# Where the sums of the fourth pair of down-weight row blocks are taken

## What was changed

All four pairs take the path of the first three: in plain unit 3 VectorE adds the sums from the ring, and SyncE's queue stores them and the raw blocks. The second read of pair 3 and GpSimd's additions go. The residual of sequence 0's second half is fetched at quad 3 and its bias added in quads 6 to 9, as in the other sequences.

```diff
-FROM_RING = (0, 1, 2)
-DN_PREP = {21: ((3, 0),), 22: ((3, 1),), 23: ((3, 2),), 24: ((3, 3),), 25: ((3, 4),)}
-DN_LAST = (("DS0", 3, 4), ("DS1", 3, 1), ("DS2", 3, 2), ("DS3", 3, 3))
...
         def quarters_dn(o):
-            if o in FROM_RING:
-                return [plain_w(o, k // 2)[:, (k % 2) * 1792:(k % 2 + 1) * 1792] for k in range(4)]
-            return [accb[:, k * 1792:(k + 1) * 1792] for k in range(4)]
+            return [plain_w(o, k // 2)[:, (k % 2) * 1792:(k % 2 + 1) * 1792] for k in range(4)]
...
         def sum_dn(o, k):
-            if o in FROM_RING:
-                n = (5 * FROM_RING.index(o) + k) % 4
-                return tmpb[:, n * 2048: n * 2048 + 1792]
-            return accb[:, 7168 + k * 1792: 7168 + (k + 1) * 1792]
+            n = (5 * o + k) % 4
+            return tmpb[:, n * 2048: n * 2048 + 1792]
...
         def dn_stored(e):
             for n in range(2):
                 e.wait_ge(*at(f"DR{n}", 3))
-            for n in range(4):
-                e.wait_ge(*at(*DN_LAST[n]))
+            ring_sums_stored(e)
...
# sync_prog
-                    if plain(s, u) and u - NQ in FROM_RING:
+                    if plain(s, u):
                         dn_store_raw(u - NQ)
                         for k in range(5):
                             dn_store(u - NQ, k)
...
-                    if s == 0:
-                        for o, k in DN_PREP.get(past[1], ()) if past is not None else ():
-                            if k == 0:
-                                dn_store_raw(o)
-                            dn_store(o, k)
...
# gpsimd_prog
-            def cast_dn(o):
-                for C in range(4):
-                    g.wait_ge(*at(f"OS{C}", 0, 0))
...
-                for k in range(2):
-                    dst = accb[:, k * 3584:(k + 1) * 3584].rearrange("p (i c) -> p i c", c=1792)
-                    g.dma_start(out=dst[:, :, 0:1536], in_=src[:, k]).then_inc(*ev("RD0", o, k, 0, by=16))
-                    g.dma_start(out=dst[:, :, 1536:1792], in_=wo[:, k]).then_inc(*(ev("RD0", o, by=16) if k else ev("RD0", o, k, 1, by=16)))
...
-                        if s == 0:
-                            for o, k in DN_PREP.get(u, ()):
-                                if k == 0:
-                                    g.wait_ge(*at("RD0", o))
-                                add_dn(g, o, k)
                         g.wait_ge(*at("sil", s, hf, j, C11))
...
-                        if s == 0 and u == 20:
-                            cast_dn(3)
...
# vector_prog, down_plain
-                        if n in FROM_RING and r == 0:
+                        if r == 0:
...
# scalar_prog
-                            if s == 0 and hf == 1 and j == 9:
-                                dn_stored(a)
-                                for C in (C21, C22, C12, C11):
-                                    load_acc(s, hf, C)
-                            if j == 3 and s > 0:
+                            if j == 3 and (s > 0 or hf == 1):
...
-                            if 6 <= j < 10 and s > 0:
+                            if 6 <= j < 10 and (s > 0 or hf == 1):
                                 add_bias(s, hf, j - 6)
-                            if s == 0 and hf == 1 and j >= 10:
-                                for C in ((C21, C22), (C12, C11))[j - 10]:
-                                    add_bias(s, hf, C)
```

More of the change, by code:

```diff
@@ L233, in build_program @@
                  "max", "nm", "ex", "rec", "bn", "pv", "gs", "nw", "gn", "ln0", "ln", "nrm", "stat", "xsum", "cp", "chain", "hm", "sil", "hp", "tsum",
-                 "add", "accb", "gp", "dp", "dr", "BL"]
-        for base, n in (("LX", 8), ("LR", 2), ("XT", 2), ("WQ", 3), ("WS", 3), ("WL", 3), ("RW", 3), ("GS", 3), ("RD", 1), ("DS", 4), ("DR", 2),
+                 "add", "accb", "gp", "dr", "BL"]
+        for base, n in (("LX", 8), ("LR", 2), ("XT", 2), ("WQ", 3), ("WS", 3), ("WL", 3), ("RW", 3), ("GS", 3), ("DS", 4), ("DR", 2),
                         ("WA", 2), ("WB", 2), ("NA", 2), ("NB", 2), ("XL", 4), ("OS", 4), ("PT", 2), ("AT", 2)):
@@ L323, in quarters_dn @@
         def quarters_dn(o):
-            if o in FROM_RING:
-                return [plain_w(o, k // 2)[:, (k % 2) * 1792:(k % 2 + 1) * 1792] for k in range(4)]
-            return [accb[:, k * 1792:(k + 1) * 1792] for k in range(4)]
+            return [plain_w(o, k // 2)[:, (k % 2) * 1792:(k % 2 + 1) * 1792] for k in range(4)]
         def sum_dn(o, k):
-            if o in FROM_RING:
-                n = (5 * FROM_RING.index(o) + k) % 4
-                return tmpb[:, n * 2048: n * 2048 + 1792]
-            return accb[:, 7168 + k * 1792: 7168 + (k + 1) * 1792]
+            n = (5 * o + k) % 4
+            return tmpb[:, n * 2048: n * 2048 + 1792]
         def sem_dn(o, k):
-            return f"DS{(5 * FROM_RING.index(o) + k) % 4 if o in FROM_RING else k % 4}"
+            return f"DS{(5 * o + k) % 4}"
         def add_dn(e, o, k):
@@ L341, in add_dn @@
             a, b, op = ((a11, a12, ALU.add), (a21, a22, ALU.add), (a11, a22, ALU.add), (a21, a11, ALU.subtract), (a12, a22, ALU.subtract))[k]
-            e.tensor_tensor(sum_dn(o, k), a, b, op).then_inc(*ev("dr" if o in FROM_RING else "dp", o, k))
+            e.tensor_tensor(sum_dn(o, k), a, b, op).then_inc(*ev("dr", o, k))
         def row_ready(e, s, ti):
@@ L350, in ring_sums_stored @@
         def ring_sums_stored(e):
-            for g in range(5 * len(FROM_RING) - 4, 5 * len(FROM_RING)):
-                e.wait_ge(*at(f"DS{g % 4}", FROM_RING[g // 5], g % 5))
+            for n in range(16, 20):
+                e.wait_ge(*at(f"DS{n % 4}", n // 5, n % 5))
         def ring_stored(e, o):
@@ L401, in unit_done @@
                     q.wait_ge(*at("dn", 0, 0, u - NQ, part, 1))
-                    if u - NQ in FROM_RING:
-                        ring_stored(q, u - NQ)
+                    ring_stored(q, u - NQ)
                 else:
@@ L425, in dn_store_raw @@
                 for n, k in ((0, 0), (1, 2)):
[L426 to L429, removed]
+                    q.wait_ge(*at(f"N{'AB'[n]}{slot_of(0, NQ + o)}", o))
                     q.dma_start(out=scr_dn[5 + n][:, o * 1792:(o + 1) * 1792], in_=quarters_dn(o)[k]).then_inc(*ev(f"DR{n}", o, by=16))
             def dn_store(o, k):
-                q.wait_ge(*at("dr" if o in FROM_RING else "dp", o, k))
+                q.wait_ge(*at("dr", o, k))
                 q.dma_start(out=scr_dn[k][:, o * 1792:(o + 1) * 1792], in_=sum_dn(o, k)).then_inc(*ev(sem_dn(o, k), o, k, by=16))
@@ L583, in gpsimd_prog @@
                     cast_gu(idx + 2)
-            def cast_dn(o):
-                for C in range(4):
-                    g.wait_ge(*at(f"OS{C}", 0, 0))
-                src = w_dn[o].rearrange("p (i k c) -> p k i c", k=2, c=1536)
-                wo = w_out[o].rearrange("p (i k c) -> p k i c", k=2, c=256)
-                for k in range(2):
-                    dst = accb[:, k * 3584:(k + 1) * 3584].rearrange("p (i c) -> p i c", c=1792)
-                    g.dma_start(out=dst[:, :, 0:1536], in_=src[:, k]).then_inc(*ev("RD0", o, k, 0, by=16))
-                    g.dma_start(out=dst[:, :, 1536:1792], in_=wo[:, k]).then_inc(*(ev("RD0", o, by=16) if k else ev("RD0", o, k, 1, by=16)))
             def cast_plain(n, r):
@@ L602, in cast_plain @@
                     g.wait_ge(*at("dn", 0, 0, old - NQ, r, 1))
-                    if old - NQ in FROM_RING:
-                        ring_stored(g, old - NQ)
+                    ring_stored(g, old - NQ)
                 dst = plain_w(n, r).rearrange("p (i c) -> p i c", c=1792)
@@ L1170, in down_plain @@
                                     v.wait_ge(*at(f"N{'AB'[side]}{slot}", n))
-                                if n == FROM_RING[0]:
+                                if n == 0:
                                     v.wait_ge(*at("hp", 0, 0, NQ - 1, C22))
                             for k in ((0, 1, 2), (3, 4))[half]:
-                                g = 5 * FROM_RING.index(n) + k - 4
-                                if g >= 0:
-                                    v.wait_ge(*at(f"DS{g % 4}", FROM_RING[g // 5], g % 5))
+                                last = 5 * n + k - 4
+                                if last >= 0:
+                                    v.wait_ge(*at(f"DS{last % 4}", last // 5, last % 5))
                                 add_dn(v, n, k)
```

## The program it belongs to

```python
def reference(x, w_qkv, w_out, b_out, w_gate, w_up, w_down):
    xn = layernorm(x)                      # x: 32 x 2048 x 1024
    q, k, v = split(xn @ w_qkv.T, 3)       # inner size 512, causal, one head
    attn = softmax(causal(q @ k.T * 512 ** -0.5)) @ v @ w_out.T + b_out
    wg, wu, wd = (w_int * (1 / 127) for w_int in (w_gate, w_up, w_down))   # hidden 3072, int32
    ffn = (silu(xn @ wg.T) * (xn @ wu.T)) @ wd.T
    return x + attn + ffn
```

## Where the time went without the edit

| what | value |
|---|---|
| time, median of 3 (lowest to highest) | 2589.91 us (2589.02 to 2590.94) |
| the profiled execution: its time, its span | 2570.95 us, 2569.4 us (core 5) |
| spans of the eight cores, 0 to 7 | 2557.3, 2565.6, 2550.3, 2562.9, 2553.3, 2569.4, 2567.0, 2546.8 us |
| TensorE busy, core 5 | 2464.4 us, 96% |
| VectorE, ScalarE, GpSimd busy | 58%, 30%, 25% |
| moved by DMA | 473.43 MB, 184 GB/s |
| granted clock, core 5: whole span; 500 to 550 us | 0.990; 0.84 |
| PE waits of 425 to 780 us for `scr_gu`: core 5, core 7 | 13.9 us, 5.6 us |

### One profiled run, no edit

How to read it: one execution, slowest core, us unless ns; L and a number is a source line. 1 busy time by engine, 2 the same in 40 slices (tenths; PEclk the granted TensorE clock), 3 DMA queues, 4 the chain that set the end, 5 groups by cost and what they waited for, 6 DMA issues and landing times.

```text
span 2569.4 us, 36525 instructions; the slowest of 8 cores (2546.8 to 2569.4 us)
## 1 busy us (share of the span) xinstructions
PE 2464.4 (96%) x11689; PEld 1129.0 (44%) x11689; DVE 1482.8 (58%) x1794; ACT 778.1 (30%) x1164; POOL 645.5 (25%) x1164
## 2 busy tenths in 40 slices
PE   4798999979999999999999999999999999999999
PEld 2354444434444444444444444444444444444444
DVE  4635654346734366766754357767773436676675
ACT  3442242313224324124414323214522432401320
POOL 1882635232311012223311011223330101101110
PEclk9899999989999999999999999999999999999999
DMA  9887789776553554577573355568665356455544
GB/s 230 196 201 161 229 246 252 194 195 236 176 165 75 138 201 161 187 242 253 176 232 89 90 155 204 167 213 291 180 207 157 71 131 213 155 166 212 208 153 164
DMA packets 219257, 473.43 MB, mean 184 GB/s; under 512 B 138816, under 2 KB 147520, under 8 KB 196928
## 3 DMA queue, kind: packets, MB, share of 16 engines
q1 hardware_dynamic: 188096, 369.64, 46.5%
q10 hardware_dynamic: 15120, 76.55, 8.9%
q0 software_dynamic: 15856, 24.91, 7.2%
HBM read 392.43 MB, written 71.57 MB: 181 GB/s over the span
## 4 chain that ended last, share of the span: by engine, by line
PE 88%; DVE 4%; DMA 3%; issue 2%; ACT 2%; POOL 1%; ACTq 0%; DVEq 0%; POOLq 0%; SPq 0%
PE psP L774 24%; PE psS L774 18%; PE psP L873 11%; PE psS L873 10%; PE psP L726 8%; PE psS L694 4%; PE psP L733 4%; PE psP L705 3%; PE psP L902 2%; PE psS L902 1%; DMA acc<-w_out 1%; PE psS L705 1%; DVE tmp L1056 1%; DMA wr<-scr_dn 1%; DVE mx L1012 1%
## 5 line engine op out<-in xcount | busy, mean ns | idle before, releaser
L1056 DVE SCALAR_TENSOR_TENSOR tmp<-psP,tmp 128x1024 f32<-128x1024 f32 x288 | 352.7, 1225 | 358.7 <-PE psP L774 333.1
L774 PE MATMUL psS<-xs,wr 128*128 128x512 bf16 x2304 | 528.6, 379 | 5.4 <-ACT h L1239 5.4
L774 PE MATMUL psP<-xn,wr 128*128 128x512 bf16 x1536 | 367.9, 383 | 21.3 <-DMA wr<-scr_gu 13.9
L647 POOL TENSOR_TENSOR h<-tmp,sil 128x512 bf16<-128x512 f32 x96 | 111.0, 1156 | 1095.7 <-ACT sil L1274 1095.7
L1056 DVE SCALAR_TENSOR_TENSOR tmp<-psS,tmp 128x1024 f32<-128x1024 f32 x288 | 351.0, 1219 | 47.7 <-PE psS L774 45.0
L774 PE MATMUL psP<-xs,wr 128*128 128x512 bf16 x1536 | 364.0, 380 | 2.0 <-DVE xs L945 1.5
L774 PEld LDWEIGHTS psS<-xs,wr 128*128 128x128 bf16 x2304 | 225.2, 98 | 277.9 <-issue 6.8
L774 PEld LDWEIGHTS psP<-xn,wr 128*128 128x128 bf16 x1536 | 150.8, 98 | 205.9 <-issue 28.3
L774 PEld LDWEIGHTS psP<-xs,wr 128*128 128x128 bf16 x1536 | 150.7, 98 | 185.4 <-issue 6.1
L726 PE MATMUL psP<-xn,h 128*128 128x512 bf16 x1024 | 228.5, 382 | 2.3 <-ACT xn L1222 2.3
L1012 DVE TENSOR_REDUCE mx<-psS 128x1 f32<-128x128 f32 (+7 forms) x64 | 82.6, 1290 | 250.1 <-PE psS L696 250.1
(11 more groups left out here) (135 smaller groups left out, 2633.2 us busy)
## 6 DMA issues: line engine op xcount, KB each, us to landing
wr<-scr_gu SPq DMA_DIRECT2D x96, 1024.0 KB, 6.2
wr<-scr_dn SPq DMA_DIRECT2D x98, 896.0 KB, 4.9
wr<-scr_gu SPq DMA_DIRECT2D x96, 768.0 KB, 5.6
acc<-x_t ACTq DMA_DIRECT2D x32, 1024.0 KB, 11.8
out<-acc SPq DMA_DIRECT2D x30, 1024.0 KB, 8.3
xst<-x_in ACTq DMA_DIRECT2D x50, 512.0 KB, 5.6
h<-scr_qkv ACTq DMA_DIRECT2D x9, 1024.0 KB, 12.7
xs<-w_gu POOLq DMA_DIRECT2D x30, 256.0 KB, 7.7
```

Of the source, the lines that this page charges most:

```text
L647: g.tensor_tensor(hpart(0, j), t3[:, 512:1024], sil[:, 0:512], ALU.mult).then_inc(*ev("hp", s, hf, j, C11))
L774: m = t.matmul(ps[:, mat * 512:(mat + 1) * 512], wr[:, w0: w0 + 128], mov, start=(start and dc == 0), stop=(dc == 3), skip_group_check=not ...
L1056: v.scalar_tensor_tensor(dst, ps, sign * DEQ, other, ALU.mult, op).then_inc(*ev("chain", s, hf, j, key))
```

## Forecast, written ahead of the run

TensorE, busy 96% of the span, was taken to bound the kernel. Savings of 9.0 + 6.1 + 2 x 1.7 + 3.0 = 21.5 us plus about 2 us of ScalarE work made 23 us: 2567 us, range 2558 to 2580.

## Measured

New time over old: 0.9943, so faster.

| | before | after |
|---|---|---|
| time, median (lowest) | 2590.99 us (2581.51) | 2578.4 us (2562.95) |
| ratio, with its 95% interval | | 0.9943 [0.992, 0.9967] |
| profiled execution: time, span of the slowest core | 2570.95, 2569.4 us | 2571.16, 2569.6 us |
| mean over the cores: start of the first quad | 210.6 us | 229.3 us |
| mean: the 12 quads of sequence 0's second half | 167.6 us | 152.3 us |

The change made the kernel faster by 0.57%, some 15 us where 23 were forecast. The 2578.4 us lie inside the forecast range of 2558 to 2580, close to its upper end.

The account below looks back on a forecast made before the run.

Parts of the forecast that it names:

- What bounds it: Whole span: TensorE sets the end, busy 96%; in sequence 0's second half it waits mostly for what the fourth pair brings.
- GpSimd's standing: Quad 4: TensorE waits 6.1 us for a product GpSimd held up, then 1.7 us of slow matmuls; both go.
- The re-read's load on the transfers: Quad 3: the 3.6 MB read shares transfers with its weights; a 9.0 us wait and 1.7 us of slow matmuls go.
- The late residual: Quads 10 and 11: moving residual and bias work earlier saves a 3.0 us wait and about 2 us of ScalarE work.
- The added sums and stores: Fourth plain unit: five VectorE additions of about 1.1 us and seven stores cost nothing, VectorE idling 5.35 us per group.
- The weight wait at quad 2: Sequence 0's second half: the shorter of two gate/up weight waits, behind 4 MB of output stores, stays.
- The rival: The 4 MB residual at quad 3 delays three quads' weights by 9.0 + 1.7 us each, 32 us: 2599 us; slower 0.05.

Follow-up runs that it names:

- the repeat: The changed kernel run once more without edit, on another chip, beside the kernel before: ratio 0.9958 [0.9939, 0.9978], six executions of 2549.49 to 2563.27 us.

## Looking back

### Why the kernel became faster, and by less than forecast

The main cause is that the fourth pair of down-weight row blocks is no longer read a second time during the second half of sequence 0. That read cost TensorE twice: 7.4 us by its transfers, which delayed the weights that TensorE works with, and 7.6 us through GpSimd, which stood on it and then held up a product. On the average core the twelve quads of that half (a quad is the gate and up product of 256 hidden rows) fell from 167.6 to 152.3 us. The prediction said 2567 us, 23 us less than before; measured were a ratio of 0.9943 [0.992, 0.9967], about 15 us, and in a repeat 0.9958 [0.9939, 0.9978], about 11 us. The direction was right and the time within the range of 2558 to 2580; two terms of the sum were too large, by 3.3 us for the transfers and by 2 us for ScalarE.

- **What bounds it: TensorE, waiting for the pair's side work.** Right: it was busy 96% of the span, and with these waits gone the twelve quads took 15.3 us less.
- **GpSimd's standing: 6.1 us and 1.7 us of slow matmuls.** Right in size. With the second read and the late fetch of the residual (the input added to the output) kept, but its data unused and the sums made by VectorE, the quads took 159.8 us against 167.4 of the kernel before (two profiles): 7.6 us. The stores moved along with the sums, but the kernel before waited for no weights in the quads after quad 3. GpSimd works in program order, so an addition that waits for a transfer holds the product behind it. The Trainium skill, "TensorE: Matmul & The Clock Gate", section "Architectural detail: the array is 16× 32×32, not 1× 128×128", states of GpSimd's queue that it is "per-Q7 strict FIFO", first in, first out; the trace agrees, where GpSimd stood 32.9 us and the product of quad 2, which TensorE had finished at 520.46 us, came only at 544.33 us.
- **The re-read's load on the transfers: 9.0 + 1.7 us.** This term was mis-sized. With the read put back and its data unused, the quads grew by 7.4 us on average, not 10.7, from under 1 us on three cores to some 19 on one. The forecast took it from one core, the slowest of one execution, which had the longest wait at quad 3 of its eight (9.0 us; the others 1.8 to 8.1). This wait differs from core to core and from one execution to the next. The Trainium skill, "DMA: Bandwidth & Descriptors", section "Issuing engines are not separate DMA queues", states that DMAs started by different engines run on the same 16 DMA engines and interleave; the trace agrees: with a read issued by GpSimd, TensorE waited up to 13.0 us for weights issued by SyncE, and without it not at all at that quad.
- **The late residual: 3.0 us and about 2 us of ScalarE work.** The 3.0 us was right: the wait stood on all eight cores of the kernel before and on none of the changed one. The 2 us was not there: with the residual fetched at quad 9 again the quads took 152.4 us, 0.1 more than in the changed kernel. ScalarE's copy in quad 11 came 2.4 us later, but TensorE waited only 0.5 us for it.
- **The added sums and stores, ahead of the second half, are free.** Right: the first down product, where they are made, took 102.0 us, 101.5 before, though VectorE's last addition waited 5.88 us for a store.
- **The weight wait at quad 2, behind 4 MB of output stores, stays.** Right: 3.9 to 7.0 us on the eight cores. With two of the four stores issued a quad later the interval to quad 2 fell from 18.4 to 12.2 us, and the quads to 148.1 us.
- **The rival, a residual at quad 3 that holds up weights.** It did not come: with the residual at quad 9 TensorE waited 3.6 to 5.3 us for weights, with it at quad 3 3.9 to 7.0 us (3.6 to 6.2 in the repeat), always at quad 2, before the residual is fetched.

The measured parts add up to 7.6 + 7.4 + 3.1 = 18.1 us on the average core, against 23. Less than that reached the time, which is that of the slowest of eight cores. In the repeat the average core gained 13.8 us (2556.5 to 2542.7) and the slowest 11.4 (2565.7 to 2554.3). Of the 4.3 us between 18.1 and 13.8, 1.2 to 2.2 came after sequence 0's second half, where the changed kernel took that much more; why, and where the rest went, stays open. Which core is slowest is decided by waits that the change does not remove. In the repeat's profile core 2, at 2551.0 us, had lost 7 us in the quads of the first half, before the change acts, and 5.5 us waiting for down weights. That second wait came in both kernels: up to 5.5 us before, 2.1 us on average in both profiles, and up to 7.6 us after, 3.8 and 2.2 us on average. Whether the change made it longer is not shown.

### What to carry to other kernels

An engine that works in program order and helps out should not wait for a transfer ahead of work that others need. A second read of data that was just on the chip cost its transfers and the engine that stood on it. When a term is a wait for a contended transfer, take its mean over the cores and not the slowest core's value, and ask which core will be slowest next. A late engine may cost little: count the wait of the engine that bounds the time, not the delay of the other (here 0.5 us, not 2.4).

### What the runs showed of the hardware

In one profiled execution the granted clock stood lower from about 60 to 228 us on all eight cores, and in the eight executions of the first timing 44 of the 64 cores of the changed kernel had a mean clock of 0.980 to 0.985 and ended at 2564.9 us on average, the other 20 at 2543.2. Core 6, windows of 12 us:

```profile
72.00:84.00 12.00, 10.05 (x46) 4.70 (x45) 5.67 (x19) 4.70 (x7) 9.61 (x12) 0.72 0.74 188
84.00:96.00 12.00, 12.00 (x63) 5.84 (x62) 2.10 (x4) 6.02 (x10) 10.21 (x11) 0.81 0.92 186
...
216.00:228.00 12.00, 11.26 (x64) 5.52 (x62) 4.23 (x6) 3.22 (x4) 0.00 (x0) 0.90 0.22 41
228.00:240.00 12.00, 9.21 (x46) 3.97 (x45) 10.03 (x9) 3.56 (x4) 0.00 (x0) 1.00 0.39 67
```

The clock stays at 0.81, which is neither 1.2 nor 2.4 GHz, and is at 1.00 again from 228 us on. It looks steady, not a mix of those two: each of the five rows of sixteen 128x512 matmuls of the attention's projections that core 6 shows from 92 to 200 us took 4.37 or 4.38 us, and such a row took 3.62 us at 241 us. The dip cost 19 us up to the first quad, more than the change brought, and hid it: both profiled spans were 2569 us. No core of the repeat's six executions, of the same program, showed it. The Trainium skill, "TensorE: Matmul & The Clock Gate", section "Seeing it yourself", states a third clock state of 13/16 that takes the whole die; the 0.81 agrees with it. By the cores' mean clocks it did not always take a whole die here: in the execution of 2577.76 us cores 0 to 5 had 0.980 to 0.983 and cores 6 and 7 had 0.994, and in that of 2562.95 us only cores 2 and 3 were low, at 0.984 and 0.983. The section's advice to budget that clock for sustained all-core work does not fit the executions compared here, where all eight cores stood at 1.00 for most of the span. Whether the kernel before had the dip in the first timing was not recorded. The medians of the executions compared were 2590.4 us before and 2573.8 after in the first timing, 2567.5 and 2553.6 in the repeat; both kernels took some 20 us less there, which would fit a dip in both, but is not shown.
